# Zero rows up to 128 for the 64- and 96-row matmul operands of layer 1, and one transpose of T_b for two turns

### Which function is being tuned?

```python
def _L1_conv_ref(x, ...):            # x: B, 96, 32, 32; E = 192, R = 6, N = 16
    xz = einsum('bchw,oc->bohw', x, in_proj_w)
    xi, z = split(xz, 2, axis=1)
    xi = silu(conv2d(xi, conv_w, conv_b, groups=E, pad=1))
    xs = stack([xf, xf[..., ::-1], xt, xt[..., ::-1]], axis=1)     # xf: by rows, xt: by columns
    dbc = einsum('bkcl,krc->bkrl', xs, x_proj_w)
    dlt, b, c = dbc[:, :, :R], dbc[:, :, R:R + N], dbc[:, :, R + N:]
    dlt = softplus(einsum('bkrl,kdr->bkdl', dlt, dt_proj_w) + dt_proj_b)
    ...                                                            # scan h over l; y = h . c + Ds
    u = layer_norm(y1 + y2 + y3 + y4) * z
    t = relu(bn(conv2d(u, c1_w, c1_b)))                            # 192 -> 384
    t = relu(bn(conv2d(t, c2_w, c2_b, groups=2 * E, pad=1)))       # 3 x 3, per channel
    t = conv2d(t, c3_w, c3_b)                                      # 384 -> 96
    ...                                                            # squeeze and excite
```

### Which lines change?

- The tiles of the second half of u, xi and of xn are read as full 128-partition tiles. The rows beyond 64 or 96 are filled with zeros: at setup on VectorE, and for xn's once more per sample on GpSimd, since its place is used by others in between. The weights get zero rows too.
- u is written over z, so that the next sample's z waits for c1 to have read it.
- In "dt", T_b is taken with all 128 rows, and w_dt has one zero-filled block for each turn group. T_b's transpose is made in the first eight turns only, 128 wide, and one ScalarE copy serves two turns.
- xB of the first eight turns is transposed with 128 rows; the second eight (xw) keep 64.

```diff
-    ("w_in", (C, 448), F32), ("w_xp", (128, 512), F32), ("w_dt", (128, 2 * E), F32), ("w_ds", (K, E), F32),
+    ("w_in", (128, 448), F32), ("w_xp", (128, 512), F32), ("w_dt", (128, 4 * E), F32), ("w_ds", (K, E), F32),
...
+        def full(i):
+            return rows(i, 1, 128)
...
-        u = [rows(17.5), rows(18.5, 1, EB)]
+        u = z
...
-        yn = u
+        yn = [rows(17.5), rows(18.5, 1, EB)]
...
-                        last = mm(px[0:m, cs], W["w_in"][:, i * 128:i * 128 + m], xn[:, cs], start=True, stop=True)
+                        last = mm(px[0:m, cs], W["w_in"][:, i * 128:i * 128 + m], full(22)[:, cs], start=True, stop=True)
                     last.then_inc(ev["inproj"], 1)
 
+                if s:
+                    pe.wait_ge(ev["xn_zero"], s)
...
-                        mm(P0[t], W["w_xp"][0:EB, 256 + t * 128:256 + (t + 1) * 128], xi[1][:, cs],
+                        mm(P0[t], W["w_xp"][:, 256 + t * 128:256 + (t + 1) * 128], full(3)[:, cs],
                            start=False, stop=True).then_inc(ev["proj"], 1)
...
-                    g = slice(64 * turn, 64 * turn + 64)
-                    p, q = pa[:, i % 2 * HL:i % 2 * HL + E], pb[:, i % 2 * HL:i % 2 * HL + 2 * E + 64]
+                    p, q = pa[:, i % 2 * HL:i % 2 * HL + 256], pb[:, i % 2 * HL:i % 2 * HL + 2 * E + 128]
...
-                    xA, xB = (xi, xw)[turn]
+                    xA, xB = (xi[0], xw[0])[turn], (full(3), xw[1])[turn]
+                    m = (128, EB)[turn]
                     pe.transpose(p[:, 0:128], chunk(xA, i % NCH), KC["k_id"][:, :])
-                    pe.transpose(p[:, 128:E], chunk(xB, i % NCH), KC["k_id"][0:EB, 0:EB]).then_inc(ev["d_tr"], 1)
+                    pe.transpose(p[:, 128:128 + m], chunk(xB, i % NCH), KC["k_id"][0:m, 0:m]).then_inc(ev["d_tr"], 1)
...
-                    pe.transpose(q[:, 2 * E:2 * E + 64], chunk(T_b[g, :], i % NCH), KC["k_id"][g, g])
-                    mm(q[:, 0:2 * E], chunk(T_b[g, :], i % NCH), W["w_dt"][g, :], start=True, stop=True).then_inc(ev["d_mm"], 1)
+                    if turn == 0:
+                        pe.transpose(q[:, 2 * E:2 * E + 128], chunk(T_b, i), KC["k_id"][:, :])
+                    mm(q[:, 0:2 * E], chunk(T_b, i % NCH), W["w_dt"][:, turn * 2 * E:(turn + 1) * 2 * E], start=True, stop=True).then_inc(ev["d_mm"], 1)
...
-                        last = mm(ps3[m][:, cs], W["w_c1"][0:EB, 384 + m * 128:384 + (m + 1) * 128], u[1][:, cs],
+                        last = mm(ps3[m][:, cs], W["w_c1"][:, 384 + m * 128:384 + (m + 1) * 128], full(1)[:, cs],
                                   start=False, stop=True)
...
-                        act.wait_ge(ev["lm_u"], s * 2)
+                        act.wait_ge(ev["c1_mm"], s * 3)
                     act.wait_ge(ev["inproj"], s * 4 + 3 + i)
                     fn(z[i], px[0:(128, EB)[i], :], ACT.Copy).then_inc(ev["in_copied"], 1)
...
-                    fn(XB[:, i, E:256], pb[:, i % 2 * HL + 2 * E:i % 2 * HL + 2 * E + 64], ACT.Copy)
+                    if i < NCH:
+                        both = pb[:, i % 2 * HL + 2 * E:i % 2 * HL + 2 * E + 128]
+                        fn(XB[:, i:TURNS:NCH, E:256], both.rearrange("p (t n) -> p t n", t=2), ACT.Copy)
...
+                o(v.memset(full(22)[C:128, :], 0.0))
+                for i in (1, 3):
+                    o(v.memset(full(i)[EB:128, :], 0.0))
...
+                if s + 1 < NB:
+                    pool.wait_ge(ev["d_v"], s * TURNS + TURNS)
+                    g.memset(full(22)[C:128, :], 0.0).then_inc(ev["xn_zero"], 1)
+                    pool.wait_ge(ev["xn_zero"], s + 1)
```

More of the change, by code:

```diff
@@ L92 @@
 ]
-EVENTS = """setup_g setup_w setup_dma pair_dma0 pair_dma1 pair_dma2 pair_wt pair_wm wsym x_in out_dma setup pad_zero pad2_zero pad0_zero
+EVENTS = """setup_g setup_w setup_dma pair_dma0 pair_dma1 pair_dma2 pair_wt pair_wm wsym x_in out_dma setup xn_zero pad_zero pad2_zero pad0_zero
  g0_sum g0_mean g0_nm g0_sq g0_var g0_ve g0_rs g0_xn g1_sum g1_mean g1_nm g1_sq g1_var g1_ve g1_rs g1_xn
@@ L139, in hybrid_kernel @@
         W = {n: sb(n, [shape[0], shape[1]]) for n, shape, _ in WEIGHTS
-             if not n.startswith(("pair", "w_1_", "w_2_", "r_"))}
-        KC = {n: sb(n, [shape[0], shape[1]], dt) for n, shape, dt in CONSTS}
+             if not n.startswith(("pair", "w_1_", "w_2_", "r_", "w_ds"))}
+        KC = {n: sb(n, [shape[0], shape[1]], dt) for n, shape, dt in CONSTS if n != "k_ds"}
         b2r = {2: sb("b2r2", [128, C]), 3: sb("b2r3", [128, C])}
@@ L162, in hybrid_kernel @@
         xb = sb("xb", [C, L])
+        W["w_ds"], KC["k_ds"] = xb[0:K, 0:E], xb[0:K, HL:HL + 128]
         arena = sb("arena", [128, 25 * L])
@@ L530, in full_scan @@
                     for h, cs in halves:
-                        last = mm(pa[0:m, cs], W["w_dt"][g, d % 2 * E + e:d % 2 * E + e + m], T_b[g, cs], start=True, stop=True)
+                        last = mm(pa[0:m, cs], W["w_dt"][g, d // 2 * 2 * E + d % 2 * E + e:d // 2 * 2 * E + d % 2 * E + e + m], T_b[g, cs], start=True, stop=True)
                     last.then_inc(ev["s_mm"], 1)
@@ L1520, in layout @@
     win = i["L1_conv_in_proj_w"].T
-    out["w_in"] = np.concatenate([win[:, :128], win[:, 128:E], win[:, 128:]], axis=1)
+    out["w_in"] = np.zeros((128, 448), f)
+    out["w_in"][:C] = np.concatenate([win[:, :128], win[:, 128:E], win[:, 128:]], axis=1)
     xp = np.zeros((256, 2, K, Q), f)
@@ L1527, in layout @@
     out["w_xp"] = np.concatenate([xp[:128].reshape(128, 256), xp[128:].reshape(128, 256)], axis=1)
-    wdt = np.zeros((2, 2, Q, 2, E), f)
+    wdt = np.zeros((2, 2, Q, 2, 2, E), f)
     for d in range(K):
-        wdt[d // 2, d % 2, N:N + R, d % 2] = i["L1_conv_dt_proj_w"][d].T
-        wdt[d // 2, d % 2, ONE_ROW, d % 2] = i["L1_conv_dt_proj_b"][d]
-    out["w_dt"] = wdt.reshape(128, 2 * E)
+        wdt[d // 2, d % 2, N:N + R, d // 2, d % 2] = i["L1_conv_dt_proj_w"][d].T
+        wdt[d // 2, d % 2, ONE_ROW, d // 2, d % 2] = i["L1_conv_dt_proj_b"][d]
+    out["w_dt"] = wdt.reshape(128, 4 * E)
     out["w_ds"] = i["L1_conv_Ds"]
```

### Where does the old version spend its time?

One profiled execution on the slowest core, in us unless ns is written; L12 is line 12 of the kernel. 1 busy time (PEld: TensorE's weight loads), 2 busy tenths in 40 slices (PEclk: granted clock), 3 DMA queues, 4 the chain that ended last, 5 costly groups with the idle time before them and its releaser, 6 DMA issues.

```text
span 1400.6 us, 9405 instructions
## 1 busy us (share of the span) xinstructions
PE 1032.1 (74%) x3275; PEld 481.6 (34%) x3275; DVE 706.7 (50%) x1212; ACT 344.8 (25%) x862; POOL 124.4 (9%) x95
## 2 busy tenths in 40 slices
PE   0179577799869566999587667998487799976455
PEld 0023122244422132444322332445232346633233
DVE  6166632444384644444649644444848512146743
ACT  0000123210023241111333342211333362122333
POOL 2000013000011031000101131000100130000000
PEclk9989655799755557999556558998565565555655
DMA  7658002755000026552000036451000000000000
GB/s 273 190 198 291 32 0 70 213 187 182 18 0 0 0 69 205 151 165 90 2 0 0 23 85 204 155 172 53 2 0 0 12 1 0 0 1 0 12 0 12
DMA packets 32160, 107.58 MB, mean 77 GB/s; under 512 B 5560, under 2 KB 6752, under 8 KB 32096
## 3 DMA queue, kind: packets, MB, share of 16 engines
q1 hardware_dynamic: 31648, 105.24, 23.7%
q10 hardware_dynamic: 448, 1.57, 0.4%
HBM read 102.08 MB, written 4.72 MB: 76 GB/s over the span
## 4 chain that ended last, share of the span: by engine, by line
PE 58%; DVE 24%; DMA 5%; SPq 5%; ACT 4%; issue 3%; POOL 1%; DVEq 0%; ACTq 0%; POOLq 0%
PE px L389 20%; DVE arena L1069 9%; DMA ring<-pool_dram 3%; PE pb L457 3%; PE pb L500 3%; PE pa L570 2%; PE pa L571 2%; SPq L307 2%; PE pa L486 2%; PE px L428 2%; PE px L429 2%; PE pb L501 2%; PE pc L623 2%; PE px L581 1%; PE pc L633 1%
## 5 line engine op out<-in xcount | busy, mean ns | idle before, releaser
L389 PE MATMUL px<-ring,wsym 128*96 128x512 f32 x624 | 299.8, 628 | 114.5 <-DVE ring L1051 114.5
L1051 DVE TENSOR_TENSOR ring<-rep,ring 128x1024 f32<-128x1024 f32 x156 | 188.2, 1234 | 130.2 <-DMA ring<-pool_dram 129.5
L1069 DVE SCALAR_TENSOR_TENSOR arena<-arena,cols 128x1024 f32<-128x1024 f32 (+1 forms) x160 | 195.7, 1223 | 4.3
L389 PEld LDWEIGHTS px<-ring,wsym 128*96 128x96 f32 x624 | 101.8, 171 | 270.2 <-issue 202.1
L1116 DVE TENSOR_TENSOR arena<-pa,k_tri 128x256 f32<-128x256 f32 x64 | 27.1, 424 | 188.6 <-PE pa L486 188.6
L1406 POOL TENSOR_TENSOR arena<-arena 128x384 f32<-128x384 f32 x64 | 75.7, 1183 | 309.1 <-ACT arena L787 309.0
L457 PE MATMUL pb<-w_dt,arena 64*128 64x384 f32 x128 | 88.7, 789 | 0.0
L408 PE MATMUL px<-arena,w_in 96*128 96x512 f32 (+1 forms) x64 | 52.4, 966 | 34.0 <-ACT arena L749 16.8
L570 PE MATMUL pa<-arena,w_c 128*128 128x512 f32 x32 | 33.2, 1141 | 32.9 <-DVE arena L1212 32.9
L731 ACT ACTIVATE XN<-XT,ln 128x96 f32<-128x96 f32 x128 | 47.4, 455 | 17.3 <-DVE ln L1022 17.3
L500 PE MATMUL pb<-arena 128*128 128x128 f32 (+1 forms) x256 | 51.4, 332 | 0.0
(11 more groups left out here) (216 smaller groups left out, 1478.7 us busy)
## 6 DMA issues: line engine op xcount, KB each, us to landing
ring<-pool_dram SPq DMA_DIRECT2D x156, 512.0 KB, 4.8
rep<-pool_dram SPq DMA_DIRECT2D x12, 512.0 KB, 4.9
pool_dram<-pooled SPq DMA_DIRECT2D x24, 128.0 KB, 2.5
rep<-pool_dram SPq DMA_DIRECT2D x8, 256.0 KB, 8.0
wsym<-pair_w_dram SPq DMA_DIRECT2D x3, 624.0 KB, 10.3
arena<-pair_m_dram SPq DMA_DIRECT2D x3, 624.0 KB, 11.3
arena<-pair_wt_dram SPq DMA_DIRECT2D x3, 624.0 KB, 11.8
arena<-pair_mt_dram SPq DMA_DIRECT2D x3, 624.0 KB, 12.8
```

The lines of the kernel that those rows point to most:

```text
L389: last = mm(px[0:C, cs], wsym[:, t * C:(t + 1) * C], slot(n)[:, cs], start=(t == 0), stop=(t == NPAIR - 1), skip_group_check=True)
L1051: v.tensor_tensor(slot(n), row(rep, PAIRS[t][1]), slot(n), mul).then_inc(ev["pair_pp"], 1)
L1069: ins = v.scalar_tensor_tensor(img(acc), src, w, img(acc), mul, add)
```

### How long did it take before?

| what | value |
|---|---|
| median of 3 runs | 1406.7 us (1404.26 to 1414.96) |
| the profiled execution | 1402.5 us, span 1400.6 us |
| TensorE busy | 1032.1 us (74%) |
| VectorE, ScalarE, GpSimd busy | 706.7, 344.8, 124.4 us |
| chain that ended last | PE 58%, DVE 24%, DMA 5%, SPq 5%, ACT 4% |
| granted TensorE clock, whole run | 0.713 |
| a GpSimd turn of "dt" (L1406, x64) | mean 1183 ns |
| a ScalarE copy of a "dt" turn (L781, x64) | mean 328 ns |

### What was predicted before the run?

The prediction took TensorE at the lower clock as the bound where the change acts. Gains of 52, 8, 9 and 20 us, less about 3 for setup, summed to -86 us: 1320 us, range 1285 to 1368.

### Did it help?

Faster: a run takes 6.9% less time than it did.

The changed kernel takes 1310.51 us, the median of four runs (1304.15 to 1320.50), beside 1408.7 us before: a ratio of 0.9306, 95% interval 0.9227 to 0.9386. The profiled execution is the longest of the four, 1320.50 us with a span of 1318.7 us and a granted clock of 0.783 (0.713 before). The trace of before is of a run shorter than its four timed ones (1402.5 us beside 1404.26 to 1414.96), so the two spans differ by 81.9 us where the medians differ by 98.2.

The account below looks back on a forecast made before the run.

Parts of the forecast that it names:

- That busyness alone does not lift the clock, and 128-row streams do after about 4 us: TensorE in the changed stages: being busy leaves the clock at 0.50; 128-row streams lift it after about 4 us.
- That zero rows count as rows: Padded TensorE operands: rows filled with zeros count as rows for the clock; if not, about 1409 us.
- c1 from 24 to 13.5 us, the two projections of "in" behind it from 7.4 to 3.7, and proj, which makes T_b and T_c, from 16 to 8: TensorE stage times: the three drops together save some 22 us for each of three overlapped samples.
- 8 were forecast: The first sample's proj: its shortening was to give 8 us of the total gain.
- 14 to 20 us for each of three overlapped samples, 52 in all: Three overlapped samples: of some 22 us saved on TensorE in each, 14 to 20 reach the end, 52 in all.
- 9 us for the last sample's c1: The last sample's c1, which taps on VectorE follow: its shortening was to give 9 us.
- 20 us for dt, 5 in each sample: dt turns, 2.2 us each: GpSimd's 1.18 us takes over at the upper clock, 5 us for each of four samples.
- 3 us for setup: Start of the kernel: setup memsets and larger weights were to cost about 3 us.
- The removed transposes: dt: the gain from removed transposes and copies was counted inside the 20 us for dt, with no separate size.

### Why was the prediction right?

The main cause is TensorE's clock. c1 is layer 1's projection from 192 to 384 channels. With the second operand of each pair padded from 64 to 128 rows, its stream was granted the upper level some 5.5 us after it began; with 64-row operands as every second one it stayed at the lower level for all of its 24 us, though TensorE never paused. With the zero rows alone taken out of the whole of layer 1, and all other edits kept, the kernel took 1403.57 us (one run; three others took about 1425), against 1310.51 with them and 1408.7 before.

- **That busyness alone does not lift the clock, and 128-row streams do after about 4 us.** Right in kind. c1 before was busy 24.09 of 24.10 us at 0.50. After, two of its instructions cost 1.71 us until 5.5 us into the first sample's stage and 0.86 us from there; in the third sample the lower price came after 3.4 us. With both operands cut to 64 rows, so that heights were equal but rows fewer, c1 ran 21 us without a pause at 0.50. The Trainium skill, in "TensorE: Matmul & The Clock Gate", Part 1, says that the gate follows how busy the engine has been. By that alone c1 would have risen before the change, and the measurement decides against so short a form of the rule.
- **That zero rows count as rows.** Right: the rows added to c1 hold zeros in both operands, and its stretch went from 0.50 to 0.79.
- **c1 from 24 to 13.5 us, the two projections of "in" behind it from 7.4 to 3.7, and proj, which makes T_b and T_c, from 16 to 8.** Measured 13.3 us, 1.88 and 1.93 us, and for the first sample's proj 9.2. The first sample's start of dt came 6.7 us nearer to that of proj, where 8 were forecast.
- **14 to 20 us for each of three overlapped samples, 52 in all.** From the start of c1 to the load of x behind c3, layer 1's last projection, 18.1 and 14.8 us were saved in the first two. In the third, from c1 to the last sample's c1, it was 27.6 us, of which 7.6 are also there with dt padded alone (233.1 to 225.5 us), so 20.0 remain: 53 in all. VectorE's waits of 12.1 and 9.1 us fell to 2.9 and 0.1, so they were TensorE's. In the first sample the chain after runs over VectorE alone from 404.6 to 443.5 us, most of it taps of convolutions, so these now bound the stretch.
- **9 us for the last sample's c1.** From its start to the end: 154.7 to 144.4 us, 10.3 less.
- **20 us for dt, 5 in each sample.** The mis-sized term. dt is sixteen turns of transposes and a product for each sample. With dt padded alone the kernel gained 12 us (ratio 0.9916), some 3 us of fills paid. Its trace has 6.1 us in the first sample and 7.6 in the last, 13.7 in all. In the first, after, a turn of TensorE fell as forecast, from 2.2 to 0.98 us. In the two samples between, nothing sure came: with dt alone padded the stretch from the load of x to the next product over pairs of channels took 41.7 and 44.2 us, beside 42.9 and 42.6 before. With the full change it held at 42.8 and 42.6. There the dt turns stand between steps of the next group norm that wait on other engines, TensorE pauses, and a dt product in the chain still took 1.29 us where it took 1.40 before.
- **3 us for setup.** Measured 3.6, from three fills of 0.91 to 0.92 us on VectorE in the chain and the gaps about them.
- **What the account left out.** With equal heights the next weight load runs under the matmul in flight. At the lower clock, two c1 instructions take 1.71 us instead of 2.00 where heights are equal. With c1 at 64 rows throughout one run took 1355.38 us, against 1373.24 with the heights mixed. Of these 18 us the four stretches that begin with c1 hold 12.9 in the traces; so even heights without any rise of the clock are worth some 13 to 18 us of what c1 gains, by one run. The forecast of 13.5 us for c1 came out even so, as it agrees with the price of 128-row instructions in even streams (0.45 us). The Trainium skill, in "TensorE: Matmul & The Clock Gate", Part 2, step 1, says that a load is pulled ahead where the row groups don't conflict or a background buffer takes it. The trace agrees for equal heights (0.85 us ahead) and shows none for 128 and 64 in turn.
- **The removed transposes.** They were counted as nothing of their own, and the runs show nothing else: with T_b transposed in all sixteen turns again the kernel took 1307.81 us, beside 1318.36 for the changed kernel on that chip, with overlapping intervals.

By the runs, c1 makes 51 to 59 us, "in" and proj together about 27 (1400.53 to 1373.24), dt about 12. With the 59 these add up to the 98 us between the medians, but only because each is the step from one of these kernels to the next, dt first; in another order the shares may differ. Some of the closeness of the sum, 86 us beside 98, is luck. dt was priced 6 to 8 us too high, and c1 too low: its own terms give at most three times 10.5 us and 9, 40.5, where the runs show 51 to 59 and the traces 48.9. What stays open is how much of the other stages' gain is load overlap and how much clock; it was not parted there.

### What carries over to other kernels?

Where TensorE is busy and a stretch is granted 0.50, look at the rows of its operands: here a tail tile of 64 rows that alternated with one of 128 held c1 at the lower clock, and zero rows cost fills of some 3.6 us and the storage. Price the gain by the wait that ends last in that stage: where TensorE ran on without a pause it came through, and where it waited on other engines' short steps it came to nothing that could be measured. Once TensorE is faster, check who bounds the stage next; behind c1 it is VectorE's taps.

### What did the runs show of the hardware that was not expected?

- In c1 the rows in use, and not the evenness of their heights or their data, decided the granted clock: 64-row operands without a pause stayed at 0.50 for 21 us. A stream of 128-row operands, every second one half zeros, rose (two instructions from 1.71 to 0.86 us).
- A matmul of 64 rows took as long as one of 128 at the same clock (1.71 us for two), but changing height at every matmul cost 0.29 us for two at the lower clock. In the timelines the weight load then starts with its matmul, and with equal heights 0.85 us before it.
